# Giving each of two side PSUM banks its own kind of job in a two-layer transformer kernel

### Which function is being tuned?

```python
h = _layernorm(x) * (1 + ca) + sa
x = x + ga * _L0_attn_ref(h, wq, wk, wv, wo, ...)    # 32 heads of 64, 8 kv heads, RoPE, causal
h = _layernorm(x) * (1 + cb) + sb
x = x + gb * _L0_ffn_ref(h, Wa, Wp, w_std, w_rec)    # 16 heads of 32, causal
...
h = _layernorm(x) * (1 + ca) + sa
x = x + ga * _L1_attn_ref(h, Wq, Wk, Wv, Wo)         # 16 heads of 32, mask above the diagonal
h = _layernorm(x) * (1 + cb) + sb
x = x + gb * _L1_ffn_ref(h, lut, gate_idx, up_idx, down_idx)
...
# grouped attention
q = rope((hs @ wq.T).reshape(b, s, 32, 64)); k = rope((hs @ wk.T).reshape(b, s, 8, 64))
probs = softmax(where(causal, q @ k.T / sqrt(64), min)); o = probs @ v
return o.reshape(b, s, 2048) @ wo.T
```

### What does the change do?

The outputs "o" all go to bank 6 and the transposes "t" all to bank 7, with queries ahead of keys; an output is done in two steps instead of three, every four steps, in the last grouped iteration as in the others (before, that one had them every two steps). `group_at` names the step in which ScalarE (and a step later VectorE) reads a group's values: it is the step of the last part of the values instead of the step after.

```diff
@@ -145,7 +145,7 @@
             self.taken.append(self.taken[-1] + self.by_act(u))
         self.values_step = {}
         for g, (h, G, _, _) in enumerate(self.group):
-            for m in range(TT + 1):
+            for m in range(TT):
                 self.values_step[self.step(self.end(g)) + self.LAG + 2 + m] = (g, m)
         self.nmax = c.sb("nmax", [P, self.SMALL])
         self.sums = c.sb("sums", [P, self.SMALL])
@@ -211,13 +211,12 @@
     def values_at(self, t):
 
 
+        return self.values_step.get(t, (None, None))
+
+    def group_at(self, t):
+
         g, m = self.values_step.get(t, (None, None))
-        return (g, m) if g is not None and m < TT else (None, None)
-
-    def group_at(self, t):
-
-        g, m = self.values_step.get(t, (None, None))
-        return g if m == TT else None
+        return g if m == TT - 1 else None
 
 
     def pe_scores(self, pe, u, q, k):
@@ -810,28 +809,27 @@
     NPC = len(pieces)
 
 
-    SIDE = {6: (("q", 0), ("q", 1), ("q", 2), ("n", 0), ("q", 3), ("n", 2), ("o", 0), ("t", 1), ("t", 2), ("o", 2), ("t", 5)),
-            7: (("kv", 0), ("kv", 1), ("kv", 2), ("n", 1), ("kv", 3), ("n", 3), ("t", 0), ("o", 1), ("t", 3), ("t", 4), ("o", 3))}
-    O_AT, LAST_O_AT = (17, 21, 25, 29), (18, 20, 22, 24)
-    T_AT, N_AT = (19, 21, 23, 25, 27, 29), (11, 13, 15, 17)
-
-    def gqa_jobs(o_at):
+    SIDE = {6: (("q", 0), ("q", 1), ("q", 2), ("n", 0), ("q", 3), ("n", 2), ("o", 0), ("o", 1), ("o", 2), ("o", 3)),
+            7: (("kv", 0), ("kv", 1), ("kv", 2), ("n", 1), ("kv", 3), ("n", 3)) + tuple(("t", n) for n in range(NT))}
+    NQT = HC // 2
+    O_AT, T_AT, N_AT = (18, 22, 26, 30), (18, 20, 22, 24, 26, 28), (11, 13, 15, 17)
+
+    def gqa_jobs():
         at_step = {s: [] for s in range(STEPS)}
         for t in range(TT):
             for z in range(2):
                 at_step[4 * t + z] += [("q", t, 2 * z), ("q", t, 2 * z + 1)]
                 at_step[4 * t + 2 + z] += [("kv", t, 2 * z), ("kv", t, 2 * z + 1)]
-        for n, s in enumerate(o_at):
-            at_step[s] += [("o", n, 0)]
-            at_step[s + 1] += [("o", n, 1), ("o", n, 2)]
-            at_step[s + 2] += [("o", n, 3)]
+        for n, s in enumerate(O_AT):
+            for z in range(2):
+                at_step[s + z] += [("o", n, 2 * z), ("o", n, 2 * z + 1)]
         for n, s in enumerate(T_AT):
             at_step[s] += [("t", n, 0)]
         for n, s in enumerate(N_AT):
             at_step[s] += [("n", n, 0)]
         return at_step
 
-    AT, LAST_AT = gqa_jobs(O_AT), gqa_jobs(LAST_O_AT)
+    AT = gqa_jobs()
     ROPE_Q_AT, ROPE_KV_AT = (2, 6, 10, 14), (4, 8, 12, 16)
     ADD_Q_AT, ADD_K_AT = (3, 7, 11, 15), (5, 9, 13, 17)
     G_VAR_AT, G_POW_AT, G_RSTD_AT, G_XN_AT = 3, 3, 5, 6
@@ -845,7 +843,7 @@
     gates = {}
     for r in range(ITS - 1):
         for t in range(TT):
-            gates[STEPS * (r + 1) + ((20, 24, 28, 32) if r < ITS - 2 else (21, 23, 25, 27))[t]] = (r, t)
+            gates[STEPS * (r + 1) + O_AT[t] + 2] = (r, t)
 
     def target(it, kind):
 
@@ -1219,10 +1217,10 @@
                     return
                 act.wait_ge(s_tr, NT * i + n + 1)
                 src = bank[6 if ("t", n) in SIDE[6] else 7]
-                if n < GC:
-                    act.activation(kt[:, i % 2, n, :], src[:, :], ACT.Copy).then_inc(s_qt, 1)
+                if n >= NQT:
+                    act.activation(kt[:, i % 2, n - NQT, :], src[:, :], ACT.Copy).then_inc(s_qt, 1)
                 else:
-                    act.activation(qt[:, i % 2, n - GC, :], src[:, :], ACT.Copy, scale=HD ** -0.5).then_inc(s_qt, 1)
+                    act.activation(qt[:, i % 2, n, :], src[:, :], ACT.Copy, scale=HD ** -0.5).then_inc(s_qt, 1)
 
             def take(it, j):
                 kind, n = JOBS[j]
@@ -1484,7 +1482,7 @@
                 it, s = heads_at(step)
                 if step in gates:
                     r, t = gates[step]
-                    res.dve_gate(dve, r, t, bank[6 + t % 2])
+                    res.dve_gate(dve, r, t, bank[6])
                 if it is not None:
                     n, z = divmod(s - GATE_AT, PARTS)
                     if 0 <= n < TT and z == 0:
@@ -1697,12 +1695,12 @@
                         mm.then_inc(res.s_y, 1)
                 elif kind == "t":
                     if n == 0:
+                        pe.wait_ge(s_qadd, TT * (i + 1))
+                    if n == NQT:
                         pe.wait_ge(s_kadd, 2 * TT * (i + 1))
-                    if n == GC:
-                        pe.wait_ge(s_qadd, TT * (i + 1))
                     for t in range(TT):
-                        src = kn[:, t, n, :, :].rearrange("p d e -> p (d e)") if n < GC else \
-                            qn[:, t, (n - GC) * P:(n - GC + 1) * P]
+                        src = kn[:, t, n - NQT, :, :].rearrange("p d e -> p (d e)") if n >= NQT else \
+                            qn[:, t, n * P:(n + 1) * P]
                         mm = pe.transpose(bank[b][:, t * P:(t + 1) * P], src, ident[:, :])
                     mm.then_inc(s_tr, 1)
                 else:
@@ -1891,7 +1889,7 @@
                 gi, gs = gqa_at(step)
                 it, s = heads_at(step)
                 if gi is not None:
-                    for kind, n, k in (LAST_AT if gi == ITS - 1 else AT)[gs]:
+                    for kind, n, k in AT[gs]:
                         gqa_side(gi, kind, n, k)
                     if gi == -1 and 0 <= gs - FIRST_T_AT < KT:
                         if gs == FIRST_T_AT:
```

### What does the profiler show before the change?

One profiled execution on the slowest core, in us unless ns is written; L12 is line 12 of the kernel. 1 busy time (PEld: TensorE's weight loads), 2 busy tenths in 40 slices (PEclk: granted clock), 3 DMA queues, 4 the chain that ended last, 5 costly groups with the idle time before them and its releaser, 6 DMA issues. The chain is left out here.

```text
span 2552.2 us, 43160 instructions
## 1 busy us (share of the span) xinstructions
PE 2378.0 (93%) x13984; PEld 1610.8 (63%) x13984; DVE 1763.5 (69%) x4221; ACT 1216.3 (48%) x3463; POOL 851.0 (33%) x1251
## 2 busy tenths in 40 slices
PE   5889999999999999987999999999999999999996
PEld 3556566666666666654666666666666665788885
DVE  5787878887787778787577877878687877312222
ACT  2354544444444444445366666676656656211111
POOL 2343434444444343332144444444343434000000
PEclk8999999999999999997999999999999998999998
DMA  9233221222232222113232122322212142701101
GB/s 347 92 117 101 100 84 63 88 75 100 84 108 73 78 84 84 63 55 125 92 112 81 59 92 82 114 80 80 89 41 100 57 172 92 276 34 71 37 17 37
DMA packets 101614, 238.34 MB, mean 93 GB/s; under 512 B 19689, under 2 KB 23785, under 8 KB 96785
## 3 DMA queue, kind: packets, MB, share of 16 engines
q1 hardware_dynamic: 101392, 235.60, 26.0%
HBM read 155.28 MB, written 80.30 MB: 92 GB/s over the span
## 5 line engine op out<-in xcount | busy, mean ns | idle before, releaser
L348 POOL TENSOR_SCALAR lay_w<-lay_w,lay_rs 128x128 f32<-128x128 f32 (+3 forms) x1024 | 696.3, 689 | 1254.8 <-DVE lay_rs L301 1254.0
L335 ACT ACTIVATE lay_w<-bank,lay_nmax 128x128 f32<-128x128 f32 (+3 forms) x1024 | 541.2, 529 | 824.4 <-DVE lay_nmax L288 817.0
L288 DVE TENSOR_REDUCE lay_nmax<-bank 128x1 f32<-128x128 f32 (+3 forms) x1024 | 493.1, 483 | 388.7 <-PE bank L238 385.6
L250 PE MATMUL bank<-all_ident,lay_w 128*128 128x128 f32 x2560 | 458.0, 278 | 13.8 <-ACT lay_pt L318 6.0
L649 DVE SCALAR_TENSOR_TENSOR lay_lut_w<-lay_eq,lay_lut,lay_lut_w 128x528 f32<-128x528 bf16 x480 | 419.2, 873 | 1.7
L318 ACT ACTIVATE lay_pt<-bank 128x128 f32<-128x128 f32 (+3 forms) x768 | 318.8, 415 | 76.6 <-PE bank L250 74.9
L250 PEld LDWEIGHTS bank<-all_ident,lay_w 128*128 128x128 f32 x2560 | 305.8, 143 | 56.3 <-issue 14.4
L1657 PE MATMUL bank<-lay_f_h,lay_f_w 128*128 128x512 f32 (+1 forms) x1056 | 255.2, 394 | 0.0
L1657 PE MATMUL bank<-lay_wo,lay_ot 128*128 128x512 f32 x768 | 211.7, 412 | 39.6 <-ACT lay_qt L1225 24.4
L234 PE MATMUL bank<-lay_m_kt,lay_m_qt 32*128 32x256 f32 (+3 forms) x1024 | 237.9, 485 | 6.1 <-ACT lay_w L335 5.6
L234 PE MATMUL bank<-lay_kt,lay_qt 64*128 64x128 f32 (+3 forms) x1024 | 224.2, 491 | 13.3 <-ACT lay_w L335 12.0
(11 more groups left out here) (157 smaller groups left out, 2987.7 us busy)
## 6 DMA issues: line engine op xcount, KB each, us to landing
h_work<-lay_hh SPq DMA_DIRECT2D x60, 512.0 KB, 3.0
lay_h<-h_work SPq DMA_DIRECT2D x15, 2048.0 KB, 8.1
x_work<-lay_x SPq DMA_DIRECT2D x24, 1024.0 KB, 4.7
lay_x<-x_work SPq DMA_DIRECT2D x24, 1024.0 KB, 6.1
w_work<-lay_lut_w SPq DMA_DIRECT2D x32, 528.0 KB, 3.1
lay_f_w<-w_work SPq DMA_DIRECT2D x11, 1536.0 KB, 11.8
lay_m_h<-h_work SPq DMA_DIRECT2D x8, 2048.0 KB, 8.0
lay_lut_w<-in_idx_dram SPq DMA_DIRECT2D x32, 264.0 KB, 2.9
```

Source lines behind the costliest of these rows:

```text
L250: mm = pe.transpose(self.bank[self.TURNED[u % len(self.TURNED)]][:, to * P:(to + 1) * P], self.w[:, u % self.WR, m * P:(m + 1) * P], self. ...
L288: dve.tensor_reduce(self.nmax[:, u % self.SMALL:u % self.SMALL + 1], self.scores(u)[:, 0:n * P], AX, ALU.max, negate=True).then_inc(self.s ...
L335: act.activation(self.w[:, u % self.WR, 0:n * P], self.scores(u)[:, 0:n * P], ACT.Exp, bias=self.nmax[:, k:k + 1], accum_out=self.sums[:, ...
L348: pool.tensor_scalar(w, w, self.rs[:, k:k + 1], 1.0, ALU.mult, ALU.mult).then_inc(self.s_norm, 1)
```

### How long did it take before?

| what | us |
|---|---|
| time, median of three (lowest, highest) | 2554.51 (2551.62, 2560.52) |
| time of the profiled execution | 2554.26 |
| its span in the trace | 2552.2 |
| TensorE busy with matmuls, whole span | 2378.0 (93%) |
| VectorE, ScalarE, GpSimd busy | 1763.5, 1216.3, 851.0 |
| stretch 149 to 670 us: TensorE, VectorE, ScalarE busy | 484.97, 409.65, 249.60 |
| stretch 670 to 1190 us: TensorE, VectorE, ScalarE busy | 475.85, 413.02, 246.68 |
| stretch 1270 to 2090 us: TensorE, VectorE, ScalarE busy | 798.46, 634.24, 522.54 |
| first matmul that reads `lay_m_h` starts at | 1239.9 |

### What happened to the run time?

Run time went down by 0.82%.

| | before | after |
|---|---|---|
| median of five runs, us | 2558.62 | 2536.55 |
| ratio of the runs, 95% interval | | 0.9918 (0.9899 to 0.9936) |
| time of the profiled execution, us | 2554.26 | 2538.10 |
| its span in the trace, us | 2552.2 | 2536.1 |
| TensorE busy, us | 2378.0 | 2406.8 |

The kernel became 0.8% faster, 22 us by the medians and 16 us by the two traces, where 49 us had been forecast.

The account below looks back on a forecast made before the run. TensorE was taken to bound the grouped stream, moving in order and paying each wait in full. Sum: 2554.5 - 55 - 11 + 9 + 8 = 2505.5 us, predicted as 2506 us, range 2486 to 2534.

Parts of the forecast that it names:

- with one bank for each kind these waits have no cause: Shared side bank, grouped stream: outputs' waits of 24.4 and 15.2 us and transposes' 14.3 us vanish once banks are separate.
- 80% of 69.3 us of waits at the side banks: Grouped stream: bank and rotated-key waits total 69.3 us; 55 us counted as gained, the softmax chain and bunched outputs taking some.
- The rival named in the forecast: Score-to-exponential chain bounds; waits return at scores almost in full, 5 us kept, about 2566 us; slower by over 0.3%: 0.04.
- 15.4 us for rotated keys: Transposes' waits for GpSimd's rotated keys, 15.4 us, go because queries come first and keys are needed eight steps later.
- 11 us from reading the values a step earlier: Attentions with 16 heads: earlier reading of values removes most of waits of 7.9 and 7.5 us, about 11 us.
- 9 us for the late load: Last grouped iteration: outputs end at step 31, lay_m_h loads some 10 us later, TensorE stands 7 to 11 us once.
- 8 us for earlier first transposes: First transpose comes a step earlier behind the last keys' rotation or a norm transpose: 16 iterations at half a us lost.

### Why was the prediction wrong?

The forecast was 2506 us, by 55 us gained at the side banks, 11 at the values, 9 lost to a late load and 8 to earlier transposes. Measured were 2536.55 us. The direction was right, the gain (22 us by the medians, 16 by the traces) less than half of the forecast. Below, iterations 2 to 14 are thirteen of the sixteen grouped iterations, and a score pair is the four matmuls that make the scores of two heads.

**Main cause.** The step that failed is "with one bank for each kind these waits have no cause". Their cause was VectorE: in the second half of a grouped iteration its program puts eleven of sixteen terms of the weight lookup (0.93 us each on average in iterations 2 to 14, and 0.39 for the comparison) ahead of and between the row maxima. ScalarE waits for the maxima with its exponentials, and so came late to read the transposes out of the side bank. With 15 of 16 lookup terms cut to 32 of 528 columns and the shared banks left alone, TensorE's waits at them fell from 58.7 to 3.4 us in iterations 2 to 14, and these from 929.2 to 854.3 us. The change took away one place where TensorE met that lateness, and it met the rest of it at the next: the second head of a score pair now waits for an exponential, the pair's matmuls run one after the other (2.26 us in place of 1.13), and the pairs' time above the undisturbed one rose from 2.8 to 35.9 us there. With the lookup cut in the changed kernel that excess was 2.2 us. Of 74.9 us that the lookup cost in that stretch 45.1 stayed. With the lookup cut the change itself gains nothing: 2467.87 us without it, 2475.18 with it.

**80% of 69.3 us of waits at the side banks.** Expected were 55 us, and 33.0 us came, all in iterations 2 to 14; with the new banks, transposes and output steps alone, and the values read in the old step, it was 34.5. The rival named in the forecast, that the waits come back at the scores, was the right mechanism, but of 58.7 us of waits there somewhat less than half was lost again, and not nearly all. Of the 15.4 us for rotated keys, which were to go too, one wait of 4.7 us ahead of the first scores only changed its name: the first transpose now waits as long for VectorE, which has just rotated the queries.

**11 us from reading the values a step earlier.** The waits aimed at, 15.4 us for the finished values in the iterations with 16 heads, went to 1.0 us, and nothing was gained: seven of these eight iterations took 785.5 us against 783.9. With that part of the change alone the kernel took 2559.02 us, ratio 1.0004 (0.9993 to 1.0015). The score pairs' time above the undisturbed one took the waits back, 37.0 to 54.4 us with 16 heads, while VectorE waited 83 us for ScalarE's copy, which does not show among the waits of the kernel before. That the second causes the first is what the program order suggests; no run parted them. The part has costs, too: with it alone the first two grouped iterations took 152.4 us against 148.8, and the last one with the gap behind it 119.9 against 115.2, which matches the 3.7 us that the whole change loses in the first two and 4.7 of its 12.6 us in the last. The trace of the whole change is 11 us longer than that of the kernel without this part (2536.1 and 2524.9 us), but the ratios to before overlap, so how much this part costs in all is open.

**9 us for the late load.** Right in mechanism, and near in size: TensorE stood 7.4 us ahead of the first matmul that reads the late buffer. With the old banks and steps for the outputs of the last grouped iteration the kernel took 2526.93 us, 9.6 less, of which the trace shows 7.9 in that iteration and the gap behind it.

**8 us for earlier first transposes.** No run shows this cost. With the new banks and transpose order but the values read in the old step, the first two grouped iterations took 149.2 us against 148.8, and no wait of TensorE for a rotation ahead of a head transpose is left in iterations 2 to 14. The one wait of 4.7 us ahead of the first scores stands in the place of an equal one, and the first scores start at 78.0 us against 78.5.

### What carries over to other kernels?

A wait for a bank names the engine that empties it, not what holds that engine. Before pricing its removal, look at what that engine did just before it emptied the bank; if it stood behind a third engine, the wait can move to the next place where the same lateness is met. The quick test is to take the load off the third engine and leave the banks as they are. And when a rearranged tail delays the last reader of a buffer, the load that overwrites that buffer has to be followed through to its first use.

### What was not expected of the hardware?

The two heads of a score pair, in different halves of the array's rows, cost 1.13 us together when issued together and 2.26 us when the second is released late, with no idle time in the record (in the whole grouped stream the pairs' time above the undisturbed one went from 29.0 to 75.9 us, while the waits recorded at its scores rose only from 12.0 to 21.8 us).

Recorded waits can also understate what leaves with them. With the lookup cut on the kernel before, the thirteen iterations became 74.9 us shorter, but TensorE's idle time fell by 56.2 us only (62.9 to 6.7); the other 18.7 us are busy time (866.30 to 847.62) on the same matmuls. A part is the clock, granted at 0.99 before and at 1.00 with the cut. Of the kernel before, a stretch with waits and the one behind it:

```profile
core 0: us, PE busy (x) PEld busy (x) DVE busy (x) ACT busy (x) POOL busy (x), PEclk, DMA share, GB/s
550.00:554.00 4.00, 2.33 (x15) 1.22 (x11) 4.00 (x10) 1.65 (x5) 0.00 (x0) 1.00 0.00 0
554.00:557.40 3.40, 3.40 (x11) 0.77 (x8) 2.41 (x4) 3.01 (x9) 1.72 (x2) 0.50 0.00 0
```

TensorE was busy 2.33 of 4 us at 2.4 GHz and then ran 3.4 us at 1.2 GHz. There are four such stretches of 3.4 us in the thirteen iterations; at half the clock I estimate them at 4 x 1.7 = 7 us lost. The other 12 us are not explained.

TensorE's busy time, 93% before and 95% after, rose by 29 us over the span while the kernel became 16 us shorter, on the same 13984 matmuls.
